# Graph network layers: adjacent slot rows, three reused regions, and masked empty slots

**Trace summary.** One profiled execution on the slowest core, in us unless ns is written; L12 is line 12 of the kernel. 1 busy time (PEld: TensorE's weight loads), 2 busy tenths in 40 slices (PEclk: granted clock), 3 DMA queues, 4 the chain that ended last, 5 costly groups with the idle time before them and its releaser, 6 DMA issues. The chain is left out here.

```text
span 7361.9 us, 212613 instructions
## 1 busy us (share of the span) xinstructions
PE 6438.8 (87%) x75033; PEld 5016.8 (68%) x75033; DVE 5135.6 (70%) x9045; ACT 4376.7 (59%) x7015; POOL 5239.4 (71%) x5304
## 2 busy tenths in 40 slices
PE   2333349999989999989999999999899999999997
PEld 1222227777767777767777777777677777777775
DVE  7666647777767777767777677777677777677776
ACT  1222226666656666656666666666566666566664
POOL 5555647777767777767777677777677777677774
PEclk7555559999999999999999999999999999999998
DMA  6888877777767777767777677777677777677776
GB/s 187 240 243 253 254 219 213 210 212 213 209 181 211 211 207 212 205 187 209 212 213 207 187 207 211 211 214 206 183 212 210 213 209 206 188 211 211 211 209 181
DMA packets 1065069, 1543.90 MB, mean 210 GB/s; under 512 B 255000, under 2 KB 599820, under 8 KB 1063700
## 3 DMA queue, kind: packets, MB, share of 16 engines
q1 hardware_dynamic: 844054, 1143.49, 50.8%
q0 software_dynamic: 169216, 340.01, 19.4%
q10 hardware_dynamic: 50750, 46.60, 2.0%
HBM read 1316.58 MB, written 215.52 MB: 208 GB/s over the span
## 5 line engine op out<-in xcount | busy, mean ns | idle before, releaser
L777 POOL DMA_INDIRECT xg<-xf_rows,src_all x4392 | 4313.2, 982 | 1541.3 <-issue 1387.9
L1447 PEld LDWEIGHTS p_w<-w_sb,ssp 128*128 128x128 f32 x16176 | 2132.9, 192 | 978.8 <-issue 880.6
L854 ACT ACTIVATE x_act<-p_lin 128x512 f32<-128x512 f32 x2024 | 1208.1, 597 | 1733.5 <-PE p_lin L1438 1715.3
L1438 PE MATMUL p_lin<-attr_sb,w_sb 101*128 101x512 f32 x4048 | 2170.9, 618 | 71.4 <-DVE ssp L1184 33.9
L1447 PE MATMUL p_w<-w_sb,ssp 128*128 128x128 f32 x16176 | 2140.8, 275 | 0.0
L1175 DVE TENSOR_TENSOR w_edge<-p_w,b_all 128x512 f32<-128x512 f32 x2022 | 1390.8, 688 | 634.4 <-PE p_w L1447 560.7
L858 ACT ACTIVATE x_act<-x_act,half_col 128x512 f32<-128x512 f32 x2024 | 1461.4, 722 | 71.1 <-issue 5.5
L1184 DVE SCALAR_TENSOR_TENSOR ssp<-p_lin,x_act 128x512 f32<-128x512 f32 x2023 | 1386.2, 685 | 28.5 <-ACT x_act L858 25.1
L856 ACT ACTIVATE x_act<-x_act 128x512 f32<-128x512 f32 x2024 | 1276.6, 631 | 64.7
L1483 PE MATMUL p_win<-slot_hot,msg 128*128 128x168 f32 x7392 | 1217.2, 308 | 44.6 <-DVE msg L1198 43.2
L1483 PEld LDWEIGHTS p_win<-slot_hot,msg 128*128 128x128 f32 x7392 | 1076.9, 191 | 48.8 <-issue 47.2
(11 more groups left out here) (147 smaller groups left out, 2266.7 us busy)
## 6 DMA issues: line engine op xcount, KB each, us to landing
slot_hot<-slot_hots SPq DMA_DIRECT2D x928, 336.0 KB
attr_sb<-attr_t SPq DMA_DIRECT2D x1101, 200.0 KB
attr_sb<-slot_attr SPq DMA_DIRECT2D x927, 200.0 KB
pick<-slot_pick SPq DMA_DIRECT2D x844, 125.0 KB
onehot<-near_hot SPq DMA_DIRECT2D x1102, 64.0 KB
xg<-xf_rows,src_all POOLq DMA_INDIRECT x4392
slot_hots<-hots_new SPq DMA_DIRECT2D x154, 336.0 KB, 9.1
slot_rows<-zeros SPq DMA_DIRECT2D x56, 572.0 KB, 7.5
```

Of the source, the lines that this page charges most:

```text
L777: nc.gpsimd.indirect_dma_start(out=xg[g % XG_BUFS][:, t * P:(t + 1) * P], out_offset=None, in_=xf_rows[p], in_offset=bass.IndirectOffsetOn ...
L854: nc.scalar.activation(x_act[s][:, :], p_lin[s][:, :], ACT.Abs).then_inc(abs_done, 1)
L1438: nc.tensor.matmul(p_lin[s][:, :], w1[w], attr_sb[j][0:lin_rows, :], start=True, stop=True).then_inc(lin_done, 1)
L1447: mm = nc.tensor.matmul(p_w[s][:, cols], ssp[s][:, cols], w2[p], start=True, stop=True)
```

**Timings so far.**

- median of 3 runs: 7354.97 us (7354.49 to 7362.11)
- profiled execution: 7363.66 us, span 7361.9 us
- busy in the span: PE 6438.8 (87%), VectorE 5135.6 (70%), GpSimd 5239.4 (71%), ScalarE 4376.7 (59%)
- last load of `slot_rows` starts at: 1053.8 us
- GpSimd's scatters start: from 55.3 to 999.1 us
- busy from 200 to 1000 us: VectorE 499 of 800 us
- 500 to 600 us: PE 39.33 us busy, granted clock 0.50, DMA share 0.83, 243 GB/s
- 1200 to 1300 us: PE 98.94 us busy, granted clock 1.00, DMA share 0.73, 212 GB/s

**Task.**

```python
# N = 5000 nodes, 165000 edges sorted by dst, 128 features, 100 edge attributes, 6 layers
C = 0.5 * (cos(edge_length * PI / 10) + 1) * (edge_length <= 10) * (edge_length >= 0)
h = x
for l in range(6):
    W = ssp(edge_attr @ mlp_w1[l] + mlp_b1[l]) @ mlp_w2[l] + mlp_b2[l]   # ssp(v) = softplus(v) - log 2
    W = W * C[:, None]
    xf = h @ conv_w1[l]
    msg = xf[src] * W
    agg = segment_sum(msg, dst, N)
    x2 = agg @ conv_w2[l] + conv_b2[l]
    h = h + (ssp(x2) @ lin_w[l] + lin_b[l])
out = layernorm(x + h)
```

**Patch.** The slot of an edge becomes (group of four blocks) * 512 + rank * 4 + (block in the group), so that the four rows which partition p of `back` receives are adjacent in DRAM. `slot_rows` holds three windows in place of 14: window w uses region w % 3, and GpSimd waits, before it reuses a region, until the window three back has been turned and masked. The regions are zeroed once. Later windows leave old records in slots that no edge fills, and VectorE multiplies the cutoff of each slot by `held`, which is 1 where the slot is filled: the rank of a sorted slot is compared with the block's count (a new matmul with ones adds it up over the partitions), and the number of an overflow slot with the window's overflow count.

```diff
--- before.py
+++ after.py
@@ -48,6 +48,7 @@
 HOTS_BUFS = 3
 HOT_CHUNK = 7
 ZERO_PARTS = 4
+REGIONS = 3
 SLOT_BUFS = 4
 FREE = 16
 H_FREE = 2
@@ -79,7 +80,7 @@
     wins = halves // PERIOD
     slot_units = SORTED + SPILL
     assert groups * GROUP == nodes and layers % 2 == 0 and 2 * wins * slot_units % SLOT_BUFS == 0 and groups % 2 == 0 and halves <= BANK
-    assert src_blocks * TILE == SORTED * UNIT and wins % 2 == 0
+    assert src_blocks * TILE == SORTED * UNIT and wins > REGIONS and wins % 2 == 0
 
 
 
@@ -147,8 +148,7 @@
     xf_rows = [nc.dram_tensor(f"xf_rows{p}", [nodes, P], F32, kind="Internal").ap() for p in range(2)]
     h_dram = nc.dram_tensor("h_dram", [P, nodes_pad], F32, kind="Internal").ap()
     REC = META + attrs
-    slots = wins * slot_units * UNIT
-    slot_rows = nc.dram_tensor("slot_rows", [slots, REC], F32, kind="Internal").ap()
+    slot_rows = nc.dram_tensor("slot_rows", [REGIONS * slot_units * UNIT, REC], F32, kind="Internal").ap()
     slot_attr = nc.dram_tensor("slot_attr", [wins * slot_units, attrs, UNIT], F32, kind="Internal").ap()
     slot_pick = nc.dram_tensor("slot_pick", [wins * slot_units, BLOCK, UNIT], BF16, kind="Internal").ap()
     slot_hots = nc.dram_tensor("slot_hots", [wins * slot_units, P, UNIT_TILES * SPAN], F32, kind="Internal").ap()
@@ -226,6 +226,10 @@
             at_least = early("at_least", [P, wt, src_blocks + 1], BF16)
             in_block = early("in_block", [P, wt, src_blocks], BF16)
             block_no = early("block_no", [P, wt])
+            four_no = early("four_no", [P, wt])
+            slot_at = early("slot_at", [P, UNIT_TILES])
+            held = early("held", [P, wins, slot_units * UNIT_TILES])
+            cut_held = [early(f"cut_held{j}", [P, UNIT_TILES]) for j in range(2)]
             pairs = early("pairs", [P, wt, wt], BF16)
             rank_in = early("rank_in", [P, wt])
             block_off = early("block_off", [P, src_blocks], BF16)
@@ -305,7 +309,8 @@
         zeros_ready = sem("zeros_ready")
         ones_ready = sem("ones_ready")
         rel_ready = sem("rel_ready")
-        slots_zeroed = [sem(f"slots_zeroed{i}") for i in range(2)]
+        slots_zeroed = [sem(f"slots_zeroed{i}") for i in range(REGIONS)]
+        cut_masked = sem("cut_masked")
         rec_loaded = [sem(f"rec_loaded{j}") for j in range(LOAD_BUFS)]
         rec_turned = sem("rec_turned")
         rec_ready = sem("rec_ready")
@@ -502,8 +507,8 @@
                 prep_order += [(what, w + 1) for what, when in of_rank if i == when and w + 1 < wins]
                 if n + LOAD_BUFS - 1 < len(sort_units):
                     prep_order.append(("load", n + LOAD_BUFS - 1))
-                if i == 2 and w + 1 < wins:
-                    prep_order.append(("zero", w + 1))
+                if w == 0 and i % 3 == 1 and i // 3 + 1 < REGIONS:
+                    prep_order.append(("zero", i // 3 + 1))
                 prep_order.append(("rec", n))
             for k, what in enumerate(("x", "proj", "high", "rest", "mid", "low")):
                 g, phase = divmod(n - k - 3, 6)
@@ -535,6 +540,8 @@
                             ("low", groups), ("h", 1), ("late", 1), ("check", 5)):
             assert [q for kind, q in prep_order if kind == what] == list(range(those)), what
 
+        held_at = slice(2 * src_blocks, 3 * src_blocks)
+
         def picks_before(q):
             return q // slot_units * SORTED + min(q % slot_units, SORTED)
 
@@ -556,12 +563,10 @@
 
             def zero_slots(w):
                 rows = slot_rows[w * slot_units * UNIT:(w + 1) * slot_units * UNIT, :]
-                if w >= 2:
-                    sp.wait_ge(slots_zeroed[w % 2], 16 * ZERO_PARTS * (w // 2))
                 for part in range(ZERO_PARTS):
                     some = slot_units * UNIT // ZERO_PARTS
                     sp.dma_start(rows[part * some:(part + 1) * some, :].rearrange("(p r) c -> p (r c)", p=P), zeros[:, :]
-                                 ).then_inc(slots_zeroed[w % 2], 16)
+                                 ).then_inc(slots_zeroed[w], 16)
 
             sp.wait_ge(zeros_ready, 1)
             zero_slots(0)
@@ -582,8 +587,9 @@
                     if n >= BACK_BUFS:
                         sp.wait_ge(back_turned, n - BACK_BUFS + 1)
                         sp.wait_ge(hots_made, n - BACK_BUFS + 1)
-                    sp.dma_start(back[n % BACK_BUFS][:, :, :],
-                                 slot_rows[n * UNIT:(n + 1) * UNIT, :].rearrange("(t p) c -> p t c", p=P)
+                    first = (w % REGIONS * slot_units + i) * UNIT
+                    sp.dma_start(back[n % BACK_BUFS][:, :, :].rearrange("p t c -> p (t c)"),
+                                 slot_rows[first:first + UNIT, :].rearrange("(p t) c -> p (t c)", t=UNIT_TILES)
                                  ).then_inc(back_loaded[n % BACK_BUFS], 16)
                 if what == "hots_store":
                     sp.wait_ge(hots_made, n + 1)
@@ -752,7 +758,11 @@
 
             for n, (w, i) in enumerate(sort_units):
                 if i == 0:
-                    wait_alone(pool, "pool", slots_zeroed[w % 2], 16 * ZERO_PARTS * (w // 2 + 1))
+                    if w < REGIONS:
+                        wait_alone(pool, "pool", slots_zeroed[w], 16 * ZERO_PARTS)
+                    else:
+                        wait_alone(pool, "pool", back_turned, (w - REGIONS + 1) * slot_units)
+                        wait_alone(pool, "pool", hots_made, (w - REGIONS + 1) * slot_units)
                     wait_alone(pool, "pool", slots_known, w + 1)
                 wait_alone(pool, "pool", rec_ready, n + 1)
                 for t in range(UNIT_TILES):
@@ -949,6 +959,8 @@
             stepped(nc.vector.tensor_copy(below[:, :], before_f[:, :]))
             stepped(nc.vector.tensor_scalar(earlier[:, :, :], earlier_f[:, :, :], 0.0, None, ALU.is_gt))
             real = halves * UNIT_TILES
+            for t in range(UNIT_TILES):
+                stepped(nc.vector.tensor_scalar(slot_at[:, t:t + 1], row_no[:, :], float(UNIT_TILES), float(t), ALU.mult, ALU.add))
             dve.wait_ge(dst_loaded, 16)
             stepped(nc.vector.tensor_copy(dst_f[:, :], dst_sb))
             dve.wait_ge(len_loaded, 16)
@@ -1005,6 +1017,7 @@
 
             def rank_pairs(w):
                 stepped(nc.vector.tensor_reduce(block_no[:, :], at_least[:, :, 1:src_blocks], AX.X, ALU.add))
+                stepped(nc.vector.tensor_reduce(four_no[:, :], at_least[:, :, UNIT_TILES:src_blocks:UNIT_TILES], AX.X, ALU.add))
                 stepped(nc.vector.tensor_tensor(pairs[:, :, :], over(block_no[:, :]), along(block_no[:, :]), ALU.is_equal))
 
             def rank_ranks(w):
@@ -1015,6 +1028,7 @@
             def rank_spilled(w):
                 dve.wait_ge(sums_spread, w + 1)
                 stepped(nc.vector.tensor_scalar(block_off[:, :], p_near[:, 0:src_blocks], float(TILE), None, ALU.min))
+                stepped(nc.vector.tensor_scalar(held[:, w, 0:src_blocks], p_near[:, held_at], row_no[:, :], None, ALU.is_gt))
                 stepped(nc.vector.tensor_tensor(
                     pairs[:, :, 0:src_blocks], in_block[:, :, :],
                     block_off[:, :].unsqueeze(1).to_broadcast([P, wt, src_blocks]), ALU.mult))
@@ -1032,9 +1046,14 @@
 
             def rank_slots(w):
                 stepped(nc.vector.scalar_tensor_tensor(
-                    out=slot_f[:, :], in0=block_no[:, :], scalar=float(TILE), in1=rank_of[:, :], op0=ALU.mult, op1=ALU.add))
+                    out=slot_f[:, :], in0=rank_of[:, :], scalar=float(UNIT_TILES), in1=block_no[:, :], op0=ALU.mult, op1=ALU.add))
+                stepped(nc.vector.scalar_tensor_tensor(
+                    out=slot_f[:, :], in0=four_no[:, :], scalar=float(UNIT - UNIT_TILES), in1=slot_f[:, :],
+                    op0=ALU.mult, op1=ALU.add))
                 dve.wait_ge(spills_spread, w + 1)
                 stepped(nc.vector.tensor_copy(spill_all[:, w:w + 1], p_near[:, src_blocks + 1:src_blocks + 2]))
+                stepped(nc.vector.tensor_scalar(held[:, w, src_blocks:], slot_at[:, :], p_near[:, src_blocks + 1:src_blocks + 2],
+                                                None, ALU.is_lt))
                 stepped(nc.vector.tensor_tensor(
                     spill_in[:, :], spill_in[:, :],
                     p_near[:, src_blocks:src_blocks + 1].to_broadcast([P, wt]), ALU.add))
@@ -1044,7 +1063,7 @@
                     op0=ALU.add, op1=ALU.subtract))
                 stepped(nc.vector.tensor_tensor(slot_d[:, :], slot_d[:, :], spilled[:, :], ALU.mult))
                 stepped(nc.vector.scalar_tensor_tensor(
-                    out=slot_no[:, w, :], in0=slot_f[:, :], scalar=float(w * slot_units * UNIT), in1=slot_d[:, :],
+                    out=slot_no[:, w, :], in0=slot_f[:, :], scalar=float(w % REGIONS * slot_units * UNIT), in1=slot_d[:, :],
                     op0=ALU.add, op1=ALU.add))
                 stepped(nc.vector.scalar_tensor_tensor(
```

(14 more changed lines are left out.)

**Estimate beforehand.** The prediction took the DMA engines to bound the preparation: 76 us from zero copies and up to 74 from slot loads, together 150, some 180 at 83%, of which 130 were kept, giving 7,225 us, range 7,155 to 7,300.

**After the run.** Run time went down by 0.93%.

| | before | after |
|---|---|---|
| median | 7358.54 us (4 runs, 7354.49 to 7371.04) | 7289.41 us (4 runs, 7284.71 to 7304.25) |
| ratio to before | | 0.9907, 95% interval 0.9887 to 0.9926 |
| profiled span | 7361.9 us | 7282.9 us |
| `far_flag` made (end of the preparation) | 1071.4 us | 997.1 us |
| rest of the span, the layers | 6290.5 us | 6285.8 us |

What follows compares the result with a forecast made beforehand.

Steps and rivals of the forecast that it cites:

- the zero copies: In the preparation, 44 of 56 zero copies go, 25.8 MB at 340 GB/s: 76 us of all sixteen engines saved.
- the larger pieces: Slot loads in the preparation take 128 pieces of 1,664 bytes, not 512 of 416: at most 60 us saved, 74 for all 154.
- divided by 0.83: Preparation's saving of 150 us at full engines was taken as some 180 us, as the large queues fill 83%.
- The sum of 150 us: Saving in the preparation at full engines, from fewer zero copies and larger slot-load pieces together.
- masks and counts: VectorE in the preparation gets 154 small products with a wait each and a few count operations per window: an estimated 30 us.
- ranking bursts: VectorE's bursts of ranking are felt more as the preparation shrinks; no separate size given.
- cap the gain at 200 us: GpSimd's scatters and their issue in the preparation need 744 us for 560, against 945 us now.
- the rounding down from 180 to 130 us: Of some 180 us saved in the preparation not all reaches the end; some 130 us were kept.
- The way to the other side: GpSimd waits some 10 us at 11 window starts; with VectorE's 30 us and little load saving, 7,385 us; slower: chance 0.03.

**Why the prediction was right on the side and in its range, and twice too large in the gain.**

The forecast was a gain of 130 us, to 7,225 us; measured were 69 us, at 7289.41.

**The main cause, as forecast: the zero copies.** The preparation's length follows its transfers, and 44 of 56 zero copies (25.8 MB) are gone. With those 44 copies issued again into rows that nobody reads, the changed kernel takes 7352.17 us in place of 7289.41, and its preparation ends at 1067.0 us in place of 997.1. The forecast had 76 us of all engines for them, from 25.8 MB at 340 GB/s; measured were 70 us in the queue of SyncE's transfers (its share times the span, with and without them), and 62 over all queues, as GpSimd's scatters took 118 us with the copies and 125 without. Of 69 us gained, some 60 are theirs.

**Mis-sized: the larger pieces.** The slot loads were to save up to 60 us for 126 of them, 74 for 154, when each takes 128 pieces of 1,664 bytes in place of 512 of 416. The forecast got this by putting on the loads all the time that SyncE's queue (q1) took beyond a rate of 340 GB/s. But q1's other transfers are slower than that too. By the packets' own records the 154 loads of the old kernel took 131 us of all engines, where the forecast's share of 139 us for 126 makes 170, and 103 in the changed kernel. With the small pieces put back in the changed kernel q1 takes 30 us of all engines more, with the large pieces alone in the old one 37 less. That is 0.19 to 0.24 us per load where 0.48 was assumed. The scatters took 7 to 8 us more in both of these comparisons, a term that the forecast did not have.

**Failed: that what the engines save comes off the end, and more, divided by 0.83.** The sum of 150 us was raised to 180 because the engines are busy 83% of the time. The engines saved 95 us in all, and the preparation became 74 us shorter. Removed bytes came off about one for one (62 to 70 us of engine time, 70 us of time), with no such factor. Removed packets came off by a third or less in the traces: 30 us of q1's engine time moved the end by 10 us, and with the large pieces alone in the old kernel 37 us moved it by 7; by the ratios to the kernel before the two gave 13 and 10 us, each uncertain by 9 us or more. The sixteen engines together stood idle for 223 us of the old preparation and for 244 of the new. A load in large pieces does not land sooner (10.0 us against 9.4, 10.7 in the old kernel with large pieces), which fits this, but is not shown to be the reason.

**VectorE: a cost that was counted and did not exist.** The forecast allowed for 30 us of masks and counts and for ranking bursts. The work was sized well: VectorE was busy for 708 us of the preparation, 677 without the masks and 667 in the old kernel. SyncE's waits for it grew from 25.5 to 105 us between 200 and 900 us. But with the masks left out the kernel took 7295.59 us, and with three quarters of its one-hot work left out (128 us of busy time) 7294.26, both no better than 7289.41. GpSimd, whose own work the forecast took to cap the gain at 200 us, was not at its limit either: in the changed preparation it still waited 161 us for ScalarE's records. So the rounding down from 180 to 130 us, done for these two engines, came nearer to the result by luck. The overestimate is the pieces and the factor.

**The way to the other side did not open.** The forecast's way to a slower kernel was that GpSimd waits some 10 us at each of 11 windows before it reuses a region. It waited 0.3 us in the whole preparation.

**What stays open.** Why engine time saved on packets turns into idle time of the engines. It is not VectorE, and not the ring of load and attribute buffers alone: with four buffers each in place of three, loads a unit earlier and no masks the kernel took 7280.34 us, at the same DMA share of 0.79, and the old small pieces cost only 6 us more there (7286.79). That run also split the remaining zero copies into smaller ones, which was not tried alone. The ring of three one-hot buffers behind it was not lengthened (VectorE waited 109 us for it in that run), nor was the DRAM side measured by itself. The rate over the preparation was 233, 234 and 235 GB/s with the copies (old kernel, copies put back, large pieces alone) and 222 to 226 without; that follows from the bytes and the times and gives no reason.

Open too is by which of two ways a zero copy costs its time: at the DMA engines, or in SyncE's queue, which was busy issuing for 661 of the 700 us from 200 to 900 us in the old kernel (62 of them for 40 zero copies) and for 564 in the changed one. No run parts the two. In the changed kernel, at least, time on that queue is not the pace: it was 624 us with three quarters of VectorE's one-hot work left out, where the preparation ended 2 us later, and 651 with the longer ring, where it ended 6 us sooner.

The Trainium skill, "DMA: Bandwidth & Descriptors", section Specifications, gives 512 bytes as the least transfer for line rate. These runs agree in direction: from 416 to 1,664 bytes the rate of the loads' packets rose from 250 to 317 GB/s, and yet the loads land no sooner.

**What to carry to other kernels.**

In a stage paced by transfers, price removed bytes by the rate of large packets beside them and take them off about one for one; price fewer, larger pieces of the same bytes much lower, and look whether the transfer's time to landing falls before counting on it. Do not divide a saving by the engines' busy share: here the engines saved 95 us and the time fell by 74. A wait that grows in the profile is no cost until a run with its cause cut shows that the end moves: cutting 128 us of VectorE's work took 62 us of waits for it away, brought 19 us of waits for TensorE, and saved no time.

**What the runs showed of the hardware that was not expected.**

- A packet of 416 bytes took 26.6 ns of an engine in the old kernel, and one of 1,664 bytes 84.0 ns in the changed one, so four small ones cost 22 ns more than one large. The load that they make up did not land later with the small ones: 9.4 us against 10.0 and 10.7, and 9.6 against 9.7 with four buffers.
- GpSimd's scatters of the same records took 118 us of all engines with a tile's rows in order and 125 with the rows of a partition adjacent (112 and 120 in the kernels with 14 regions). The slot loads had larger pieces as well, and with four buffers the two stood at 118 and 119 us, so it is not shown that the addresses alone make the scatters dearer.
- A zero copy of 572 KB costs 1.6 us of all sixteen engines (70 us by 44) and makes the preparation longer by the same 1.6 us, although the engines are idle for 21 to 25% of it in every run.
